# First layer norm multiplied in at keys and queries, doubled attention steps, smaller side pieces and four FFN chunks at the start, in a transformer layer on eight cores

### Which function is being tuned?

```python
def _layernorm(x, axis=-1, eps=1e-5):
    m = jnp.mean(x, axis=axis, keepdims=True)
    v = jnp.var(x, axis=axis, keepdims=True)
    return (x - m) / jnp.sqrt(v + eps)
...
q = (x @ Wq.T).reshape(b, t, N_HEADS, HEAD_DIM)
kv_latent = x @ Wkv_down.T
k = (kv_latent @ Wk_up.T).reshape(b, t, N_HEADS, HEAD_DIM)
v = (kv_latent @ Wv_up.T).reshape(b, t, N_HEADS, HEAD_DIM)
scores = jnp.einsum('bqhd,bkhd->bhqk', q, k) * scale
out = jnp.einsum('bhqk,bkhd->bqhd', jax.nn.softmax(scores, axis=-1), v)
return out.reshape(b, t, N_HEADS * HEAD_DIM) @ Wo.T
...
h = jax.nn.silu(x @ wg.T) * (x @ wu.T)
return h @ wd.T
...
x = x + _L0_attn_ref(_layernorm(x), ...)
x = x + _L0_ffn_ref(_layernorm(x), ...)
```

### Which lines change?

The first layer norm is no longer multiplied into the block. The block is centred in place, keys are computed from it, and the inverse deviation is multiplied in where the keys (VectorE `kv`) and the queries (VectorE `queries`) are copied out of PSUM. Means and mean squares are split into calls of their own; the key matmuls wait for the centring (`v_cent`) and no longer for the scaled block (`v_xh`), and the first block's keys are ahead of the fold of the first query weights. The square of the mean is taken by ScalarE, and VectorE takes three quarters of the block's squares. `attend` computes the scores of two steps and then the values of two steps; the work beside attention is put in parts between the doubled steps. The copy and squares of the second layer norm's input are made chunk by chunk with the residual, and its scaling moves to the next query block. Four weight chunks instead of two are held for gate and up, the second two in the space of the folded query weights, and twelve FFN units instead of six come ahead of the last token block.

```diff
-FFN_UNITS = ([(c, tb) for c in (0, 1) for tb in (0, 1, 2)] + [(0, 3), (1, 3)]
-             + [(c, tb) for c in range(2, NFC) for tb in range(NTB)])
+NW = 4
+FFN_UNITS = ([(c, tb) for tb in range(NTB) for c in range(NW)]
+             + [(c, tb) for c in range(NW, NFC) for tb in range(NTB)])
 FFN_HALF = NHALF * NTB
-FFN_EARLY = 6
+FFN_EARLY = NW * (NTB - 1)
...
-    MEAN = hid_f[:, 11776:12288]
...
+    rb = nc.alloc_sbuf_tensor("rb", [128, 1024], BF16).ap()
+    RB = [rb[:, 0:512], rb[:, 512:1024], hid[:, 23552:24064], hid[:, 24064:24576]]
...
+    WGU = [wgu[:, i * 2048:(i + 1) * 2048] for i in range(2)] + [wat[:, i * 2048:(i + 1) * 2048] for i in range(2)]
+    WG = [w[:, 0:1024] for w in WGU]
+    WU = [w[:, 1024:2048] for w in WGU]
...
+            e.wait_ge(p_qp, NU)
+            load_gate_up(2)
+            load_gate_up(3)
...
-                if tb == NTB - 1 and c + 2 < NFC:
+                if tb == NTB - 1 and c + NW < NFC:
                     e.wait_ge(p_up, n + 1)
-                    load_gate_up(c + 2)
...
+            def first_mean_sq(tb):
+                e.wait_ge(a_sq, tb + 1)
+                e.wait_ge(v_sq, tb + 1)
+                if tb > 0:
                     e.wait_ge(v_qp, 1)
-                else:
-                    e.wait_ge(v_kvt, tb)
-                stats(tb, SQ1[tb % 2])
+                    e.wait_ge(v_var, tb)
+                mean_sq(tb, M1, SQ1[tb % 2])
...
                 e.wait_ge(d_wkv, 16)
-                e.wait_ge(v_xh, tb + 1)
+                e.wait_ge(v_cent, tb + 1)
+                if tb > 0:
+                    e.wait_ge(a_msq, tb + 1)
                 for c in range(NCH):
-                    m = e.matmul(M0, WKV[:, c * 128:(c + 1) * 128], xh_at(c, tb),
...
-                m.then_inc(p_qp, 1)
+                if hi == NCH:
+                    m.then_inc(p_qp, 1)
...
-            def project(tb, o, M):
+            def project(tb, o, M, lo=0, hi=NPAIR):
                 e.wait_ge(v_u, 2 * NPAIR * (tb + 1))
...
-            first_stats(0)
+            first_mean(0)
+            first_mean_sq(0)
+            kv(0)
+            kv_turn(0)
             e.wait_ge(v_var, 1)
+            e.wait_ge(a_msq, 1)
             fold_q(0)
-            e.wait_ge(v_wat, 1)
-            kv(0)
             queries(0, M1)
-            kv_turn(0)
-            for s in range(NSTEP):
-                u, kc = s // NKC, s % NKC
-                qb, p = u // NPAIR, u % NPAIR
-                if u == 0 and kc in (4, 8, 12):
-                    e.wait_ge(v_var, kc // 4 + 1)
-                    kv(kc // 4)
-                    kv_turn(kc // 4)
+            def attend(u, g):
+                s = u * NKC + 2 * g
                 scores(s)
-                if u == 0 and kc in (1, 5, 9):
-                    first_stats((kc + 3) // 4)
-                if u > 0 and kc == 0:
+                scores(s + 1)
+                if u > 0 and g == 0 or g > 2:
                     values(s - 2)
-                elif u > 0 and kc == 1:
-                    values(s - 2)
-                elif kc == 3:
-                    values(s - 3)
-                elif kc == 4:
-                    values(s - 3)
-                    values(s - 2)
-                elif kc > 4:
-                    values(s - 2)
-                if qb == 0:
-                    if p < 3 and kc == (13 if p == 0 else 1):
-                        if p == 0:
-                            e.wait_ge(v_kvt, NTB)
-                            e.wait_ge(v_var, NTB)
-                        else:
+                    values(s - 1)
+                elif g == 2:
+                    for i in range(4, 0, -1):
+                        values(s - i)
+            for g in range(8):
+                if g in (2, 4, 6):
+                    kv(g // 2)
+                    kv_turn(g // 2)
+                attend(0, g)
+                if g in (0, 2, 4):
+                    first_mean(g // 2 + 1)
+                if g in (1, 3, 5):
+                    first_mean_sq(g // 2 + 1)
+                if g == 6:
+                    e.wait_ge(v_kvt, NTB)
+                    e.wait_ge(v_var, NTB)
+                    fold_q(1)
+                if g == 7:
+                    e.wait_ge(v_wat, 2)
+                    queries(1, M0)
...
+            for u in range(NPAIR, NU):
+                tb, p = u // NPAIR - 1, u % NPAIR
+                w = tb * NCH
+                for g in range(8):
+                    attend(u, g)
+                    if g in (0, 1) and u + 1 < NU:
...
                         if p == 0:
                             e.wait_ge(v_msb, NPAIR)
-                            e.wait_ge(v_msq, NTB + tb)
                         else:
-                            e.wait_ge(v_wo, w + (0, 2, 7, 8)[p])
-                        queries(u + 1, M0)
-                    if p == 0 and kc in (9, 11, 13):
-                        o = (kc - 9) // 2
+                            e.wait_ge(v_wo, w + 3 * p - 1)
+                        queries(u + 1, M0, (0, 2)[g], (2, 8)[g])
+                    if p == 0 and g in (4, 5):
+                        e.wait_ge(v_var, NTB + tb)
+                        project(tb, 0, M1, 2 * g - 8, 2 * g - 6)
+                    if p == 0 and g in (6, 7):
...
+                    if p in (1, 2):
+                        o = 3 * p - 1
+                        if g == 3:
+                            e.wait_ge(v_wo, w + o)
+                            project(tb, o, M1)
+                        if g in (4, 5):
                             e.wait_ge(v_qp, u + 2)
-                        project(tb, o, M0 if o in (4, 6) else M1)
-                    if p == 2 and kc == 4:
-                        e.wait_ge(v_wo, w + 6)
-                        project(tb, 7, M1)
-                    if p == 3 and kc == 9:
+                            project(tb, o + 1, M0, 2 * g - 8, 2 * g - 6)
+                        if g in (6, 7):
+                            e.wait_ge(v_wo, w + o + 1)
+                            project(tb, o + 2, M1, 2 * g - 12, 2 * g - 10)
+                    if p == 3 and g in (3, 4):
                         e.wait_ge(v_wo, w + NCH)
-                        if u + 1 < NU:
-                            e.wait_ge(v_qp, u + 2)
-                        e.wait_ge(v_xb, tb + 1)
-                        stats(NTB + tb, SQ2)
+                        e.wait_ge(v_xb, w + NCH)
+                        mean(NTB + tb, M1, 4 * g - 12, 4 * g - 8)
+                    if p == 3 and g in (5, 6):
+                        e.wait_ge(v_mean, tb + 1)
+                        e.wait_ge(v_sq, NTB + w + NCH)
+                        mean_sq(NTB + tb, M1, SQ2, 4 * g - 20, 4 * g - 16)
...
-                e.wait_ge(d_wg[c % 2], 16 * (c // 2 + 1))
-                e.wait_ge(v_xh, NTB + tb + 1)
+                e.wait_ge(d_wg[c % NW], 16 * (c // NW + 1))
+                e.wait_ge(v_xh, tb + 1)
...
-            gate_up(0)
-            gate_up(1)
-            gate_up(2)
+            for n in range(4):
+                gate_up(n)
             tb = NTB - 1
             e.wait_ge(v_var, 2 * NTB - 1)
             for o in range(NCH):
                 if o >= 2:
                     e.wait_ge(v_wo, tb * NCH + o - 1)
                 project(tb, o, (M0, M1)[o % 2])
-            gate_up(3)
-            gate_up(4)
+                if o % 2 == 1:
+                    gate_up(4 + o // 2)
             e.wait_ge(v_wo, NTB * NCH)
-            e.wait_ge(v_xb, NTB)
-            stats(2 * NTB - 1, SQ2)
-            gate_up(5)
+            e.wait_ge(v_xb, NTB * NCH)
+            mean(2 * NTB - 1, M0)
+            gate_up(8)
+            e.wait_ge(a_sq, NTB + NCH)
+            mean_sq(2 * NTB - 1, M1, SQ2)
+            for n in range(9, FFN_EARLY):
+                gate_up(n)
             for half in range(2):
                 for n in range(FFN_EARLY if half == 0 else FFN_HALF, FFN_HALF * (half + 1)):
                     gate_up(n)
...
                              AF.Square).then_inc(a_sq, 1)
+            def square_mean(tb):
+                e.wait_ge(v_mb, tb + 1)
+                if tb > 0:
+                    e.wait_ge(a_rstd, tb)
+                e.activation(var_t, M0, AF.Square).then_inc(a_msq, 1)
...
-                e.activation(MEAN, var_t, AF.Ln).then_inc(a_ln, 1)
+                e.activation(var_t, var_t, AF.Ln).then_inc(a_ln, 1)
                 e.wait_ge(a_ln, n + 1)
-                if n > 0:
-                    e.wait_ge(v_xh, n)
-                e.activation(rb, MEAN, AF.Exp, scale=-0.5).then_inc(a_rstd, 1)
+                e.activation(RB[n % NTB], var_t, AF.Exp, scale=-0.5).then_inc(a_rstd, 1)
...
             square(0)
+            square_mean(0)
             rstd(0)
-            square(1)
             for tb in range(NTB):
                 for kc in range(4):
                     expo(4 * tb + kc)
+                    if tb + 1 < NTB and kc == 1:
+                        square(tb + 1)
+                    if tb + 1 < NTB and kc == 2:
```

(182 more changed lines are left out.)

134 lines of the change are left out of this document (56 added, 78 removed).

### Where does the old version spend its time?

One profiled execution on the slowest core, in us unless ns is written; L12 is line 12 of the kernel. 1 busy time (PEld: TensorE's weight loads), 2 busy tenths in 40 slices (PEclk: granted clock), 3 DMA queues, 4 the chain that ended last, 5 costly groups with the idle time before them and its releaser, 6 DMA issues.

```text
span 903.3 us, 11721 instructions; the slowest of 8 cores (897.1 to 903.3 us)
## 1 busy us (share of the span) xinstructions
PE 846.8 (94%) x3960; PEld 335.7 (37%) x3960; DVE 346.4 (38%) x396; ACT 321.4 (36%) x376; POOL 56.3 (6%) x104
## 2 busy tenths in 40 slices
PE   6577999999999999897999999999999999999998
PEld 2222232222222222243444444444444444444443
DVE  2653546556557646674121212222212121122222
ACT  1332687887878778712111111000011111110000
POOL 8000000000000000021000000000110000000000
PEclk9776999999999999999999999999999999999999
DMA  8999452000000000019231322100192212111223
GB/s 118 161 171 189 96 186 94 1 1 1 1 1 1 1 1 1 1 21 154 37 47 23 48 36 35 24 1 1 14 150 46 37 34 47 27 21 48 94 94 139
DMA packets 25750, 49.77 MB, mean 55 GB/s; under 512 B 1760, under 2 KB 5856, under 8 KB 25696
## 3 DMA queue, kind: packets, MB, share of 16 engines
q0 software_dynamic: 17264, 32.25, 23.1%
q1 hardware_dynamic: 8432, 16.78, 5.3%
HBM read 72.88 MB, written 8.39 MB: 90 GB/s over the span
## 4 chain that ended last, share of the span: by engine, by line
PE 86%; DVE 4%; ACT 4%; issue 2%; DMA 2%; ACTq 0%; POOL 0%; DVEq 0%; POOLq 0%
PE pm L473 18%; PE ps L433 12%; PE ps L438 12%; PE ps L302 8%; PE pu L316 7%; PE pu L433 6%; PE pu L438 6%; PE pu L318 5%; ACT att L498 3%; PE pm L290 3%; PE pm L325 3%; PE pm L225 2%; PE pm L272 2%; PE pm L217 2%; DMA xh<-x 1%
## 5 line engine op out<-in xcount | busy, mean ns | idle before, releaser
L498 ACT ACTIVATE att<-ps 128x1024 bf16<-128x1024 f32 x256 | 242.4, 1036 | 95.0 <-PE ps L302 94.7
L473 PE MATMUL pm<-hid,att 128*128 128x512 bf16 x768 | 166.1, 379 | 2.3 <-DVE hid L672 2.3
L522 ACT ACTIVATE kva<-ps 128x512 bf16<-128x512 f32 x64 | 38.2, 597 | 272.6 <-PE ps L433 272.6
L433 PE MATMUL ps<-xh,wgu 128*128 128x512 bf16 x512 | 122.0, 381 | 3.2 <-DVE xh L563 3.2
L438 PE MATMUL ps<-xh,wgu 128*128 128x512 bf16 x512 | 121.7, 381 | 0.0
L302 PE MATMUL ps<-att,kva 64*128 64x512 bf16 x512 | 98.1, 386 | 13.0 <-ACT att L498 11.0
L473 PEld LDWEIGHTS pm<-hid,att 128*128 128x128 bf16 x768 | 75.0, 98 | 93.4 <-issue 3.2
L672 DVE SCALAR_TENSOR_TENSOR hid<-ps,kva 128x512 bf16<-128x512 f32 x64 | 44.2, 691 | 169.1 <-PE ps L438 169.0
L316 PE MATMUL pu<-att,kvt 128*128 128x512 bf16 x256 | 100.2, 391 | 2.1 <-ACT att L498 1.6
L318 PE MATMUL pu<-att,kvt 128*128 128x512 bf16 x256 | 97.8, 382 | 0.0
L695 DVE TENSOR_TENSOR xr<-pm,xr 128x512 f32<-128x512 f32 x64 | 44.3, 692 | 124.1 <-PE pm L473 124.1
(11 more groups left out here) (74 smaller groups left out, 488.8 us busy)
## 6 DMA issues: line engine op xcount, KB each, us to landing
xr<-x SPq DMA_DIRECT2D x4, 2048.0 KB, 12.9
out<-xr SPq DMA_DIRECT2D x7, 1024.0 KB, 4.5
wgu<-wg POOLq DMA_DIRECT2D x24, 256.0 KB, 3.8
wgu<-wu POOLq DMA_DIRECT2D x24, 256.0 KB, 4.5
att<-wd POOLq DMA_DIRECT2D x24, 256.0 KB, 11.7
xh<-x POOLq DMA_DIRECT2D x4, 1024.0 KB, 26.0
xr<-wq POOLq DMA_DIRECT2D x8, 512.0 KB, 41.4
hid<-wo POOLq DMA_DIRECT2D x8, 512.0 KB, 62.9
```

What stands on the lines that cost most here:

```text
L433: m = e.matmul(G, WG[c % 2][:, k * 128:(k + 1) * 128], xh_at(k, tb), start=(k == 0), stop=(k == NCH - 1))
L473: m = e.matmul((M0, M1)[i % 2], WD[:, c * 1024 + o * 128:c * 1024 + (o + 1) * 128], hid_at(c, tb), start=(c == 0), stop=(c == NHALF - 1))
L498: e.activation(PT[s % NP], PS[s % 2], AF.Exp, scale=SC_ATTN).then_inc(a_exp, 1)
L522: e.activation(SILU[n % 4], GU[n % 3][0], AF.Silu, scale=INV127).then_inc(a_silu, 1)
```

### How fast was the old version?

| quantity | value |
|---|---|
| time, median of 3 runs | 905.03 us (903.37 to 905.37) |
| profiled execution, its time and its span | 905.07 us, 903.3 us |
| TensorE busy | 846.8 us (94%) |
| VectorE, ScalarE busy | 346.4 us (38%), 321.4 us (36%) |
| granted TensorE clock from 20 to 40, 40 to 60, 60 to 80, 80 to 100 us | 0.83, 0.81, 0.67, 0.75 |
| TensorE busy in those four stretches | 12.49, 11.24, 13.83, 16.52 us |
| TensorE busy from 440 to 460 us | 20.00 us, clock 1.00 |
| exponentials of attention on ScalarE | 242.4 us, 256 of 1036 ns |

### Did it help?

New time over old: 0.9633, so faster.

The changed kernel takes 871.29 us (median of 4 runs, 869.71 to 872.5) against 904.36 us before: a ratio of 0.9633, 95% interval 0.9612 to 0.9654, so about 33 us less. The forecast was 845 us, range 828 to 862. Times, medians and ratios here leave out executions in which the cores of one die ran at a lower mean clock and took 8 to 15% longer.

A forecast was written before the change was run, and what follows sets the result against it. It held that the first query group, the other fifteen and the FFN entry matter, TensorE being nearly always busy afterwards. 22 + 28 + 7 = 57 us, about 60 with some clock gain, gave 845 us, range 828 to 862.

The forecast's parts named there:

- the clock in the first group: First query group: some gain from the clock, raising the summed 57 us to about 60 us.
- Keys after the centring: First group: key matmuls start after centring; 4 us off before the first score, 6 us from each of three later blocks, 22 us.
- Doubled steps: Other groups: 0.2 us saved per two steps, 6.4 us a query block; block 68.5 us instead of 76.0, 28 us in all.
- 1 us of ScalarE idling returned by small pieces: Query blocks: ScalarE idle 1.02 us before the second-layer statistics; small pieces of side work should return about 1 us.
- The rival that was named: Attention: with two score buffers doubled steps serialise, 2.75 us against 2.4, losing 42 us over 120 steps; slower 0.04.
- Entry to the FFN: FFN entry: twelve early units hide the last normalisation and the 4.26 us gate-weight transfer, uncovered part only: 7 us.

### Why was the prediction right or wrong?

The direction was right, and the size was wrong by almost half: 33 us were gained where 60 were forecast. The kernel went from 904.4 to 871.3 us because the keys of the first group no longer wait for the scaled block (about 21 us), because nothing stalls at the entry to the FFN (8 us), and by 3 to 4 us in the rest of attention. The forecast for that rest, 28 us, is the step that failed: it took the work that doubled steps save on TensorE for time saved, and its sum put the wait for exponentials in the loop over two score buffers at nothing. A further 3 us, added for the clock in the first group on top of its 22, did not come either.

- **Keys after the centring: right, 22 us forecast, 21 to 22 measured.** The forecast let the keys start after the centring and not after the scaling, 4 us off before the first score and 6 us in each of three later blocks. The second group's first scores moved from 94.86 to 73.20 us on the slowest cores. By the medians of the eight cores 4.3 us went before the first score and 5.5 in each of three later blocks, so the terms were right too. One reason was loosely put: the first block's keys do not come behind the queries, they now run ahead of the fold of the query weights. The main cause is shown by a run: with the scaling put back on the block and all else as changed, the second group began at 98.47 us and the ratio to the kernel before rose from 0.963 to 0.989. Part of the gain is the clock: the key matmuls that followed waits of 4.5 to 5.1 us took 3.57 us, and those that follow waits of 0.3 to 0.4 us take 1.89; the granted clock from 40 to 60 and 60 to 80 us rose from 0.81 and 0.67 to 0.91 and 1.00.

- **Doubled steps: the TensorE time was saved, but not the kernel's time.** The prediction counted 0.2 us less TensorE work for two steps, 32 times in a query block, as time gained, 6.4 us, and added 1 us of ScalarE idling returned by small pieces: 28 us over groups 1 to 15. Measured were 3.3 us (4.0 by the medians), and 74.9 and 76.3 us a query block where 68.5 were forecast. With half of the exponentials' columns left out, the changed kernel's attention after the first group fell from 283 to 257 us and the old order's from 286 to 277: the new order does need 19.6 us less of TensorE, 5.3 us a query block. All but 3.3 us of this, about 16 us, was lost again. Some 3 to 4 us of it are the lowered clock at block ends, told below; the rest is waiting for exponentials. In that stretch the trace has TensorE waiting for them 40 times, 18.1 us in all, against 19 times and 12.6 us before, and such a row understates what a wait costs: a round shows 0.30 us and is 4.36 - 3.88 = 0.48 us longer than TensorE needs. In a round an exponential ends, the next scores go into the freed buffer, four value matmuls, a piece (a small part of the side work) and the scores of the next step follow, and only then does the next exponential start. The trace shows 4.36 us for four steps with their pieces, where TensorE alone needs 3.88 (measured with halved exponentials) and ScalarE alone 3.70 (four at 0.925 us). With two score buffers neither engine is full; the round is the bound. Taking the doubling away and leaving the pieces gave 868.96 us against 871.29: the doubling bought nothing. The rest of the new order, with its smaller pieces, did: in that run attention took 280.2 us against 286.3 before.

- **The rival that was named was this one, sized too large.** The prediction set serialised score buffers at 2.75 us a doubled step and weighed them only as a way to end slower than 905 us. They cost 4.36 / 2 = 2.18 us, which is enough to take the gain and not enough to lose time. The mistake was to add TensorE's saved work without walking once through the loop over the two buffers with the numbers at hand; two exponentials of 1.03 and 0.92 us, scores of 0.39 and 0.34, values of 0.98 and a piece of 0.43 come to 4.09, and handovers between the engines to the other 0.27.

- **Hold-up at block ends: a small part.** The second layer norm's logarithm and exponential, ahead of a block's last exponential, made TensorE wait 1.76 us, and on the slowest core the granted clock was 0.83 over the 10 us around it. Moved into the next block for two blocks of three, they still cost a wait of 1.53 us, but the clock there stayed at 1.00 on all cores. The kernel took 867.73 us instead of 871.29, and attention after the first group 279.2 us instead of 282.3 by the medians of the cores.

- **Entry to the FFN: right, 7 us forecast, 8.2 measured.** Before, TensorE waited 3.17 us for the last normalised block, 1.85 us for gate weights and 1.2 us between projections, and lost 1.7 us at a lowered clock; after, it waits for nothing from the first gate matmul, at 356 us, on to 420 us; the wait for the last exponential of attention (1.6 us, before and after) lies just ahead of it. This was read from the two traces; no run put the entry back, so how it divides between the four weight chunks, the twelve early units and the earlier normalisation is open.

The Trainium skill, page "TensorEngine Tiling (Array Packing)", section "Key Properties", says that a change of tiling mode drains TensorE. The traces show a price at the change and not its cause: a pair of 64-row scores holds the chain 0.32 us behind 128-row values, and a second pair adds 0.21.

The Trainium skill, page "Perfetto Trace Analysis", section "Optimization Strategy", says that the same gap repeating on the engine that should be full can mean that there is not enough SBUF or PSUM to allocate the next tile. The traces have such gaps: TensorE's wait of 0.30 us returns in every round, and ScalarE's of 0.43 to 0.58 us ahead of every fourth exponential. That a third score buffer would close them is not shown; no run tried one.

### What carries over to other kernels?

Work saved on one engine counts only up to the next bound. Where two engines hand tiles back and forth through two buffers, that bound is the round through both of them, so add up one round by durations (producer, consumer, everything that stands in order between two handovers) before counting savings. A scale by row or column that commutes with a matmul is worth moving behind it when it stands in a chain of short waits: here putting it back cost 24 us, some of it by the clock that the waits cost. Before two kernels are compared stretch by stretch, look at more cores than the slowest: here one core's late input and another's longer spell of low clock shifted 3 us between two stretches. To see whether an order really saves an engine work that waiting hides, shorten the other engine's instructions in both orders and compare.

### What did the runs show of the hardware?

- The granted clock follows short waits in attention unevenly. In one execution of the changed kernel all eight cores had the same wait of 1.76 us at the ends of two query blocks. After 13 of these 16 waits the granted clock was 0.83 over a window of 10 us (what a third at 1.2 GHz and the rest at 2.4 would give), after the other 3 it stayed at 1.00. After waits of 1.53 to 1.54 us in another arrangement it stayed at 1.00 in all 16 places.
- What one such stretch costs can be read from cores that run the same program: in that other arrangement attention after the first group took 279.2 to 279.3 us on the six cores whose clock stayed at 1.00, and 280.8 us on the two that had one stretch of 0.83. In the changed kernel it took 280.4 to 280.8 us with one, 282.3 with two and 283.1 with three.
- Halving an exponential's columns from 1024 to 512 shortened it from 1022 to 594 ns on average.
